# The token MLP in three float32r terms, with up and down products interleaved

**Trace summary.** The page is one execution under the profiler, slowest core; times in us unless marked ns, Lnnn a source line. Parts: engine busy times, 40 slices in busy tenths (PEclk is TensorE's granted clock), DMA queues, the critical chain, the costliest instruction groups (busy, mean ns, idle before and its releaser), DMA issues. The chain is left out here.

```text
span 4578.3 us, 78805 instructions
## 1 busy us (share of the span) xinstructions
PE 4153.1 (91%) x21924; PEld 2847.3 (62%) x21924; DVE 2922.0 (64%) x6361; ACT 1757.8 (38%) x3345; POOL 1726.6 (38%) x2014
## 2 busy tenths in 40 slices
PE   2998799899989968999999999999988999999999
PEld 1665665566556646666666666666665666666666
DVE  4443422222222227777777777777777999999998
ACT  0222112221222115555555555555554444444444
POOL 5440144443444343333333333333333443444343
PEclk8555899999999989999999999999999999999999
DMA  2221100100010000010000000000001111111111
GB/s 76 62 62 51 28 28 28 37 27 27 27 37 27 23 20 28 28 31 28 29 29 29 30 27 31 27 31 27 31 26 40 46 46 45 45 46 47 45 45 41
DMA packets 190668, 164.74 MB, mean 36 GB/s; under 512 B 36241, under 2 KB 187794, under 8 KB 190610
## 3 DMA queue, kind: packets, MB, share of 16 engines
q1 hardware_dynamic: 181138, 153.83, 10.9%
q0 software_dynamic: 4096, 4.20, 0.5%
q10 hardware_dynamic: 5376, 5.97, 0.4%
HBM read 96.82 MB, written 67.11 MB: 36 GB/s over the span
## 5 line engine op out<-in xcount | busy, mean ns | idle before, releaser
L1347 PE MATMUL ps_gu<-w_gu,ff_xqt 128*128 128x352 f32 x2048 | 641.4, 466 | 0.9 <-ACT ff_xqt L1306 0.9
L1347 PEld LDWEIGHTS ps_gu<-w_gu,ff_xqt 128*128 128x128 f32 x2048 | 380.4, 191 | 203.8 <-issue 3.0
L918 POOL TENSOR_SCALAR_AFFINE_SELECT at_probs<-at_probs 128x2048 f32<-128x2048 f32 x128 | 256.6, 2005 | 625.8 <-ACT at_probs L987 625.8
L762 DVE TENSOR_TENSOR x<-ps_y,xb 128x1024 f32<-128x1024 f32 x32 | 39.2, 1225 | 687.7 <-PE ps_y L722 687.7
L722 PE MATMUL ps_y<-w,hid 128*128 128x256 f32 x2048 | 474.8, 395 | 0.8 <-ACT hid L672 0.8
L1003 PE MATMUL ps_tr<-ident,at_stack 128*128 128x128 f32 x3072 | 433.6, 277 | 35.6 <-ACT at_qt L931 31.9
L705 PE MATMUL ps_h<-x1t,w 128*128 128x512 f32 x1024 | 449.3, 597 | 0.0
L722 PEld LDWEIGHTS ps_y<-w,hid 128*128 128x128 f32 x2048 | 407.7, 201 | 61.2 <-ACT hid L672 1.6
L1003 PEld LDWEIGHTS ps_tr<-ident,at_stack 128*128 128x128 f32 x3072 | 342.9, 141 | 106.2 <-ACT at_qt L931 55.2
L1373 PE MATMUL ps_dn<-w_dn,ff_hqt 128*128 128x256 f32 (+1 forms) x1536 | 379.2, 389 | 1.9 <-ACT ff_hqt L1330 1.9
L1144 DVE TENSOR_REDUCE at_neg_max<-ps_s 128x8 f32<-128x1024 f32 x256 | 313.4, 1224 | 104.8 <-PE ps_s L1060 103.4
(11 more groups left out here) (203 smaller groups left out, 8124.0 us busy)
## 6 DMA issues: line engine op xcount, KB each, us to landing
residual<-emb SPq DMA_DIRECT2D x128, 128.0 KB, 1.7
res_in<-residual SPq DMA_DIRECT2D x32, 512.0 KB, 4.3
mixed<-h_out SPq DMA_DIRECT2D x32, 512.0 KB, 3.2
at_h_in<-mixed SPq DMA_DIRECT2D x128, 128.0 KB, 2.0
at_h_again<-mixed SPq DMA_DIRECT2D x128, 128.0 KB, 2.2
attended<-at_h_new SPq DMA_DIRECT2D x128, 128.0 KB, 2.0
ff_h_in<-attended SPq DMA_DIRECT2D x128, 128.0 KB, 2.0
ff_h_again<-attended SPq DMA_DIRECT2D x128, 128.0 KB, 2.1
```

The source lines that it names most:

```text
L918: nc.gpsimd.affine_select(out=probs[s][:, :, :], in_=probs[s][:, :, :], compare_op=ALU.is_ge, fill=0.0, base=0, pattern=[[0, N_HEAD], [1, ...
L1347: last = nc.tensor.matmul(ps_gu[:, n, 0:HALF], xqt[s][:, k, :], w_gu[:, k, n * HALF:(n + 1) * HALF], start=(k == 0), stop=(k == HALVES - 1))
```

**Old kernel.**

| | before |
|---|---|
| median of 3 runs | 4580.62 us (4579.75 to 4581.84) |
| the profiled execution, its own time | 4580.04 us |
| its span in the profile | 4578.3 us |
| TensorE busy over the span | 4153.1 us (91%) |
| VectorE, ScalarE, GpSimd busy | 2922.0, 1757.8, 1726.6 us |
| 700 to 1600 us (token MLP): TensorE, VectorE, ScalarE, GpSimd busy | 813.7, 217.6, 184.6, 386.3 us |
| granted TensorE clock, 700 to 1600 us | 0.95 |

**Task.**

```python
x = xb2.transpose(0, 2, 1, 3).reshape(B, T, D)          # inverse transform of the mixed modes
x = x + residual
x = layernorm(x, ln1_g, ln1_b)                          # D = 256
h = jax.nn.gelu(x @ mlp_w1 + mlp_b1, approximate=False) # 256 -> 1024
x = x + h @ mlp_w2 + mlp_b2                             # 1024 -> 256
x = layernorm(x, ln2_g, ln2_b)
```

**Modification.** Each operand of the two MLP products is split into a high part (rounded to float32r) and a low part (the rest, again in float32r), and each product becomes three: high x high, high x low, low x high. The weights are split in the setup. The low part of the hidden layer comes from a second Gelu that ScalarE writes back into the PSUM buffer, from which VectorE subtracts the high part; the low part of x comes likewise from the transposes in PSUM. Up block m and down block m-2 take turns on TensorE, with the hidden layer in four slots in place of eight blocks. The first norm's scale is multiplied into the up weights and its bias into the up bias; the transposes take the plain normalised x, and GpSimd computes only the residual (two passes in place of three). The sum with the residual stays in PSUM. The feed-forward weights are written to DRAM in the setup and read back at the start of the attention stage. TensorE's part, and what feeds it:

```diff
                sp.wait_ge(loaded_embed, 16 * EMBED)
+                sp.wait_ge(w_evacuated, TILES)
+                sp.wait_ge(pads_set, 1)
+                sp.dma_start(kept_gu, w_gu_t[:, :, :]).then_inc(w_kept, 16)
+                sp.dma_start(kept_dn, w_dn_t[:, :, :]).then_inc(w_kept, 16)
+                sp.wait_ge(w_kept, 32)
...
+                act.wait_ge(loaded_mlp, 16 * MLP_LOADS)
+                for k in range(HALVES):
+                    nc.scalar.activation(w1h[:, k, :], w1[:, k, :], ACT.Copy, scale=ln1_col[:, 0, k:k + 1]).then_inc(mlp_high, 1)
+                nc.scalar.copy(w2h[:, :, :], w2[:, :, :]).then_inc(mlp_high, 1)
...
+                dve.wait_ge(mlp_high, HALVES + 1)
+                dve.wait_ge(loaded_mlp, 16 * MLP_LOADS)
+                for k in range(HALVES):
+                    v.scalar_tensor_tensor(out=w1l[:, k, :], in0=w1[:, k, :], scalar=ln1_col[:, 0, k:k + 1],
+                                           in1=w1h[:, k, :].bitcast(F32), op0=ALU.mult, op1=ALU.subtract)
+                v.tensor_tensor(w2l[:, :, :], w2[:, :, :], w2h[:, :, :].bitcast(F32), ALU.subtract)
+                v.tensor_tensor(b12[:, :], ln1_b[:, :], b2[:, :], ALU.add)
+                dve.wait_ge(shifted, 1)
+                v.tensor_tensor(b1g[:, :], b1[:, :], ps_b[:, :], ALU.add)
...
+                pe.wait_ge(loaded_mlp, 16 * MLP_LOADS)
+                for m in range(HIDT):
+                    for k in range(HALVES):
+                        last = nc.tensor.matmul(ps_b[:, m:m + 1], w1[:, k, m * P:(m + 1) * P], ln1_col[:, 1, k:k + 1],
+                                                start=(k == 0), stop=(k == HALVES - 1))
+                last.then_inc(shifted, 1)
...
-                def scale1(i, s):
+                def residual1(i, s):
                     pool.wait_ge(tm_n1, i + 1)
-                    nc.gpsimd.tensor_tensor(y1[:, :, :], y1[:, :, :], bcast_seq(ln1_g), ALU.mult).then_inc(tm_g1, 1)
+                    after(pool, tm_x2, i - 1)
+                    nc.gpsimd.tensor_tensor(xb[s][:, :, :], y1[:, :, :], bcast_seq(ln1_g), ALU.mult).then_inc(tm_g1, 1)
                     pool.wait_ge(tm_g1, i + 1)
-                    after(pool, tm_x2, i - 1)
-                    nc.gpsimd.tensor_tensor(xb[s][:, :, :], y1[:, :, :], bcast_seq(ln1_b), ALU.add).then_inc(tm_xb, 1)
-
-                def bias2(i, s):
-                    pool.wait_ge(tm_xb, 2 * i + 1)
-                    pool.wait_ge(tm_xt, HALVES * (i + 1))
-                    nc.gpsimd.tensor_tensor(xb[s][:, :, :], xb[s][:, :, :], bcast_seq(b2), ALU.add).then_inc(tm_xb, 1)
+                    nc.gpsimd.tensor_tensor(xb[s][:, :, :], xb[s][:, :, :], bcast_seq(b12), ALU.add).then_inc(tm_xb, 1)
 
...
-                run_steps(pool, N, [(1, norm1), (1, scale1), (0, pick), (1, bias2), (2, norm2), (2, scale2)], LAG)
+                    nc.gpsimd.tensor_tensor(h_out[s][:, :, :], x2[:, :, :], bcast_seq(ln2_b), ALU.add).then_inc(tm_out, 1)
+
+                run_steps(pool, N, [(1, norm1), (3, norm2), (1, residual1), (0, pick), (3, scale2)], LAG)
 
...
-                def gelu(i, s):
-                    after(act, tm_down, i)
-                    for m in range(HIDT):
+                def gelu(m):
+                    def fn(i, s):
                         act.wait_ge(tm_up, HIDT * i + m + 1)
-                        nc.scalar.activation(hid[:, m, :], ps_h[m % 2][:, :], ACT.Gelu, bias=b1[:, m:m + 1]).then_inc(tm_gelu, 1)
+                        after(act, tm_down, HIDT * i + m + 1 - HS)
+                        nc.scalar.activation(hidh[m % HS][:, :], ps_h[m % 2][:, :], ACT.Gelu, bias=b1g[:, m:m + 1]).then_inc(tm_high, 1)
+                        act.wait_ge(tm_high, HIDT * i + m + 1)
+                        nc.scalar.activation(ps_h[m % 2][:, :], ps_h[m % 2][:, :], ACT.Gelu, bias=b1g[:, m:m + 1]).then_inc(tm_gelu, 1)
+                    return fn
 
                 def take_x(i, s):
+                    after(act, tm_up, HIDT * (i - 1))
                     for k in range(HALVES):
                         act.wait_ge(tm_xt, HALVES * i + k + 1)
-                        after(act, tm_up, HIDT * (i - 1))
-                        nc.scalar.copy(x1t[s][:, k, :], ps_a[k][:, :]).then_inc(tm_x1t, 1)
-
-                run_steps(act, N, [(1, take_modes), (2, gelu), (1, take_x)], LAG)
+                        nc.scalar.copy(x1th[s][:, k, :], ps_a[k][:, :]).then_inc(tm_x1h, 1)
+
+                run_steps(act, N, [(2, gelu(0)), (1, take_modes), (2, gelu(1)), (2, gelu(2)), (2, gelu(3)), (2, gelu(4)),
+                                   (2, gelu(5)), (1, take_x), (2, gelu(6)), (2, gelu(7))], LAG)
...
+                def up(m):
+                    def fn(i, s):
+                        if m == 0:
+                            pe.wait_ge(tm_x1h, HALVES * (i + 1))
+                            pe.wait_ge(tm_x1l, HALVES * (i + 1))
+                        after(pe, tm_low, HIDT * i + m - 1)
+                        cols = slice(m * P, (m + 1) * P)
+                        for k in range(HALVES):
+                            nc.tensor.matmul(ps_h[m % 2][:, :], w1h[:, k, cols], x1th[s][:, k, :], start=(k == 0), stop=False)
+                            nc.tensor.matmul(ps_h[m % 2][:, :], w1h[:, k, cols], x1tl[s][:, k, :], start=False, stop=False)
+                            last = nc.tensor.matmul(ps_h[m % 2][:, :], w1l[:, k, cols], x1th[s][:, k, :],
+                                                    start=False, stop=(k == HALVES - 1))
+                        last.then_inc(tm_up, 1)
+                    return fn
+
+                def down(m):
+                    def fn(i, s):
+                        pe.wait_ge(tm_high, HIDT * i + m + 1)
+                        pe.wait_ge(tm_low, HIDT * i + m + 1)
+                        if m == 0:
+                            after(pe, tm_x2, i)
+                        for b in range(SEQS):
+                            tok = slice(b * P, (b + 1) * P)
+                            nc.tensor.matmul(y_of(b), hidh[m % HS][:, tok], w2h[:, m, :], start=(m == 0 and b % 2 == 0), stop=False, skip_group_check=True)
+                            nc.tensor.matmul(y_of(b), hidh[m % HS][:, tok], w2l[:, m, :], start=False, stop=False, skip_group_check=True)
+                            last = nc.tensor.matmul(y_of(b), hidl[m % HS][:, tok], w2h[:, m, :],
+                                                    start=False, stop=(m == HIDT - 1), skip_group_check=True)
+                        last.then_inc(tm_down, 1)
+                    return fn
+
+                run_steps(pe, N, [(2, up(0)), (3, down(6)), (1, turn_modes), (2, up(1)), (3, down(7)), (1, inverse),
+                                  (2, up(2)), (2, down(0)), (2, up(3)), (2, down(1)), (2, up(4)), (2, down(2)),
+                                  (2, up(5)), (2, down(3)), (1, turn_x), (2, up(6)), (2, down(4)), (2, up(7)), (2, down(5))], LAG)
...
+                def low(m):
+                    def fn(i, s):
+                        dve.wait_ge(tm_high, HIDT * i + m + 1)
+                        dve.wait_ge(tm_gelu, HIDT * i + m + 1)
+                        after(dve, tm_down, HIDT * i + m + 1 - HS)
+                        nc.vector.tensor_tensor(hidl[m % HS][:, :], ps_h[m % 2][:, :], hidh[m % HS][:, :].bitcast(F32),
+                                                ALU.subtract).then_inc(tm_low, 1)
+                    return fn
+
+                def low_x(i, s):
+                    after(dve, tm_up, HIDT * (i - 1))
+                    for k in range(HALVES):
+                        dve.wait_ge(tm_x1h, HALVES * i + k + 1)
+                        nc.vector.tensor_tensor(x1tl[s][:, k, :], ps_a[k][:, :], x1th[s][:, k, :].bitcast(F32), ALU.subtract).then_inc(tm_x1l, 1)
 
...
-                run_steps(dve, N, [(1, first), (2, second)], LAG)
+                    statistics(i, lambda b: x2[:, b, :], stats2, tm_st2, mv2, tm_mv2, tm_rs2)
+
+                def second_norm(i, s):
+                    dve.wait_ge(tm_mv2, i + 1)
+                    dve.wait_ge(tm_rs2, 2 * (i + 1))
+                    for b in range(SEQS):
+                        last = nc.vector.tensor_scalar(x2[:, b, :], x2[:, b, :], mv2[:, b, 0:1], rs2[:, b:b + 1], ALU.subtract, ALU.mult)
+                    last.then_inc(tm_n2, 1)
+
+                run_steps(dve, N, [(3, low(7)), (2, low(0)), (2, low(1)), (3, second), (1, first), (2, low(2)), (3, second_stats),
+                                   (2, low(3)), (1, first_norm), (2, low(4)), (3, second_norm), (2, low(5)), (1, low_x), (2, low(6))], LAG)
...
+                act.dma_start(w_gu[:, :, :], kept_gu).then_inc(ff_weights, 16)
+                act.dma_start(w_dn[:, :, :], kept_dn).then_inc(ff_weights, 16)
```

(128 more changed lines are left out.)

10 lines of the change are left out of this document (4 added, 6 removed).

**Estimate beforehand.** TensorE was taken to set the token MLP's pace: 11.5 + 15.4 + 2.7 + 0.5 gives about 30.1 us a turn, 4.5 less, 145 us over 32 turns; less about 14 us setup, net about 130. Predicted 4450 us, between 4390 and 4530.

**After the run.** The edit saved 5.8% of the run time.

The kernel after takes 4313.81 us (4313.15 to 4314.56, four runs) against 4581.23 us for the kernel before in the same comparison: 0.9417 of it, 95% interval 0.94 to 0.9433, or 267 us less. It is faster, and by about twice what was forecast.

What follows compares the result with a forecast made beforehand.

Steps and rivals of the forecast that it cites:

- the price of a float32r record with 256 columns: Token MLP down products: 0.16 us between starts in a long stream, from four attention scores products; range 0.16 to 0.205 us.
- up, 48 records: Token MLP up products, 512 columns: 48 records in place of 32, at 0.24 us each, 11.5 us a turn.
- down, 96 records: Token MLP down products, 256 columns: 96 records in place of 64, at 0.16 us each, 15.4 us a turn.
- transposes and inverse: Rest of TensorE's turn in the token MLP: transposes and the inverse transform, 2.7 us.
- waits left: New short waits of TensorE in a token MLP turn: 0.5 us.
- setup, once: Splitting the weights and storing 2.2 MB of later weights at the setup block's end; the store about 14 us.
- the wait for GpSimd goes: Token MLP transposes of x: the new order hides the 3.12 us wait for xb, most of the 4.5 us saved a turn.
- the chain of a PSUM buffer lies behind other products: Token MLP: with up and down products interleaved, a buffer's two Gelus and a subtraction are covered; no size given.
- said to have room: Token MLP: VectorE's subtractions are of like size to ScalarE's Gelus, 11 us in a turn of 30.
- The stated danger: Token MLP records at 0.205 us (256 columns) and 0.32 (512): turn 38 us, kernel about 4690 us; slower overall 0.09.

**Why the prediction was wrong.**

The direction was right, the size was not: 131 us less were forecast, 267 us less measured, below the range. The step that failed is the price of a float32r record with 256 columns: 0.16 us in the sum, 0.118 us in the kernel. The main cause of the outcome has two parts of like size. The wait of TensorE for GpSimd, with the stretches at half clock that go with it, is worth 139 us: the kernel before went from 4580.5 to 4441.4 us when its transposes took the plain normalised rows, ahead of GpSimd's scale and bias, and the up products left these two out. The other 127 us come from the float32r terms and the interleaving together, and neither gives them without the other: the new order with float32 products took 4431.0 us, the three terms in the old order 4431.0 us, both together 4313.8 us. In turns of the stage: 34.92 us before, 30.55 without the wait, 29.91 with the order alone, 30.15 with the terms alone (both of these also without the wait), 26.38 after.

Step by step:

| term of a turn | forecast, us | measured, us |
|---|---|---|
| the turn before | 34.65 | 34.92 |
| up, 48 records | 11.5 | 11.2 |
| down, 96 records | 15.4 | 11.3 |
| transposes and inverse | 2.7 | 2.8 |
| waits left | 0.5 | 1.3 |
| the turn after | 30.1 | 26.38 |
| setup, once | 14 | 3.7 |

(The measured terms add up to 26.6 us. A turn in mid-stage lasts 26.7 us; the mean of 26.38 us includes the shorter turns at the stage's end.)

- **The price of a float32r record with 256 columns failed.** It was taken as 0.16 us, from four scores products in the attention stage of the kernel before: their four weight loads span 0.64 us, a quarter of which is 0.16, and the four products themselves 0.82 us, a quarter of which, 0.205, was the upper bound. Records start 0.118 us apart in the kernel after, and 32 more of them with 16 of 512 columns lengthened a turn by 5.99 us, where these prices, less the wait that vanished, give 6.2 us. At 96 records the error is 4.0 us a turn, 129 us in 32 turns, nearly the whole shortfall of 136 us; the other terms were each off by less and nearly cancel. The trace of the kernel before held the right price. Its timeline at those four products shows it, cut to single records, TensorE first, then its weight loads:

```profile
2008.97 0.38 PE L1055 MATMUL ps_s<-causal_neg,ident_bf 128*128 128x512 bf16 x1
2009.00 0.47 PE L1060 MATMUL ps_s<-at_kt_diag,at_qt 128*128 128x256 f32 x1
...
2008.98 0.19 PEld L1060 LDWEIGHTS ps_s<-at_kt_diag,at_qt 128*128 128x128 f32 x1
...
2009.19 0.19 PEld L1060 LDWEIGHTS ps_s<-at_kt_diag,at_qt 128*128 128x128 f32 x1
...
2009.43 0.19 PEld L1060 LDWEIGHTS ps_s<-at_kt_diag,at_qt 128*128 128x128 f32 x1
```

  The first of the four products starts 0.03 us behind a bfloat16 product of 512 columns and is 0.47 us long, as it stands in line behind it. The other three end 0.82 - 0.47 = 0.35 us later, 0.117 us each. The loads are the same: the second starts 0.21 us behind the first, the fourth 0.24 us behind the second, so 0.12 us apart, and the span of the four holds the whole 0.19 us of the last. Dividing the span of a short group by its count put the neighbour's time and the length of the last record into the price.
  The Trainium skill, TensorE: Matmul & The Clock Gate, section Back-to-back issue gap, has an isolated gap of columns / 2.4 + 2.5 ns at full clock: an estimate by it is 109 ns for 256 columns and 216 ns for 512. The rows of the kernel after show 118 and 233 ns, 8% more. The same section has about 131 ns a product in a sustained stream of 512 columns; here the stream runs at 233 ns, and the measurement decides.
- **That the wait for GpSimd goes held; that it is most of the gain, and that the new order hides it, did not.** The wait went in the old order too, once the transposes no longer needed GpSimd's passes, and was worth 139 of the 267 us. It is taking the plain normalised rows that removes it, which the kernel after can do because the scale and the bias are folded into the weights and their bias. No run has the new order with transposes that still wait for GpSimd, so what the order alone would hide is not shown.
- **The clock was not in the sum.** The kernel before had 10.2 us of each 105.8 us of the stage at 1.2 GHz. With the wait removed the granted clock is 1.00 in the whole stage; that is worth about 1.25 us a turn, 40 us. The turn before was read with such a stretch in it and the turn after was added up from prices at full clock, so this gain stood in the forecast unnamed and is no part of the shortfall. The stretch had also spoiled a base: the down products' 14.86 us, from which 0.232 us for a float32 record was taken. The two turns ahead of it in the timeline of the kernel before, TensorE, show it:

```profile
1128.47 1.09 PE L714 MATMUL ps_a<-ident,xb 128*128 128x128 f32 x8 [3.07 <-POOL xb L638]
1129.39 13.98 PE L722 MATMUL ps_y<-w,hid 128*128 128x256 f32 x64
...
1162.23 1.96 PE L714 MATMUL ps_a<-ident,xb 128*128 128x128 f32 x8 [3.11 <-POOL xb L638]
1163.98 16.07 PE L722 MATMUL ps_y<-w,hid 128*128 128x256 f32 x64
```

  Each time the engine comes out of a wait of 3.1 us. In the first turn it goes on at full clock, in the second the transposes take 1.96 in place of 1.09 us and the same 64 records 16.07 in place of 13.98 us.
- **That the chain of a PSUM buffer lies behind other products held, and needs the interleaving.** With the old order and three terms TensorE waited 3.9 us a turn for the subtraction. With the new order one wait is left, 1.3 us a turn where 0.5 was forecast, some 27 us more in all: the low part of the sixth hidden block comes late from VectorE (see the last section). VectorE, which was said to have room, is busy three quarters of the time.
- **The setup cost was too high by 10 us, and stood in the wrong place.** 14 us were scaled up from 512 KB in 3.2 us, at the end of the setup; the 2.2 MB landed in two transfers within 6.6 us of their issue, at 82.3 us, while GpSimd's gathers went on to 95.7 us. The embedding began 3.7 us later because one copy of GpSimd's took 4.57 in place of 0.19 us beside VectorE's splitting of the weights; that is read from the timeline and was not tried in a run.
- **The stated danger did not come.** A turn of 38 us needed records of 0.205 and 0.32 us; they are 0.118 and 0.233 us. (The 4690 us given for it is such turns alone, without the 14 us of setup.)

**What to carry to other kernels.**

Price an instruction that is pipelined by the distance of the starts in a long stream, or, in a short group, by the ends behind its first record; a short group's span divided by its count charges it with the work in front of it and with its drain. When a product is split into more, cheaper terms, see that the time of what empties PSUM is covered too: here neither the terms nor the order moved the time by more than 11 us beyond the lost wait, and together they gave 127 us. Before that, ask whether the engine that sets the pace waits at all for an elementwise pass that can be folded into weights: without that wait, and with scale and bias left out, the kernel took 139 us less here.

**What the runs showed of the hardware that was not expected.**

**Half clock from one wait a turn.** The kernel before had one wait of 3.1 us in each turn of 35 us, with TensorE busy nearly all the rest, and its granted clock fell to 1.2 GHz in two of three turns, 10.2 us in each 105.8 us: at 1161.38 us, 0.85 us before the end of one wait, and at 1198.93 us, 0.08 us behind the next. Without that wait the clock stayed at 2.4 GHz. Three terms in the old order idled more, 3.9 us a turn, but in four waits of at most 1.2 us, and kept 2.4 GHz through the whole stage. So the sum of the idle time does not tell these two kernels apart; whether the length of the single wait does is not shown, as their records differ too.

**A VectorE pass three to six times as long beside GpSimd.** The norms' passes over 256 elements took 0.41 us each in the kernel before, where none of the 256 ran beside a GpSimd instruction. In the kernel after the second norm has 128: the 39 that ran beside none took 0.40 to 0.41 us, the other 89 took 1.16 to 2.56 us. Its timeline:

```profile
1017.67 2.42 POOL L692 TENSOR_TENSOR xb<-y,ln_g 128x1024 f32<-128x1024 f32 x1 [1.12 <-DVE y L827]
1018.10 6.05 DVE L860 TENSOR_SCALAR x<-x,mv,rs 128x256 f32<-128x256 f32 x4
...
1020.17 2.40 POOL L694 TENSOR_TENSOR xb<-xb,b 128x1024 f32<-128x1024 f32 x1
1022.51 1.16 POOL L680 COPY modes<-spectrum 128x512 f32 x1
...
1024.08 0.68 DVE L835 TENSOR_TENSOR hidl<-ps_h,hidh 128x512 fp32r<-128x512 f32 x1
```

The first pass runs from 1018.10 to 1020.24 us, 0.15 us past the end of GpSimd's first pass, and the four together last until GpSimd's work pauses, 6.05 us. The subtraction behind them comes at 1024.08 us, and the up block that needs it waits 1.23 us. The Trainium skill, SBUF — State Buffer, section SBUF: two separate sides, says that VectorE and GpSimd share a pair of ports under an exclusive lock: a GpSimd instruction, or a VectorE one in a two-port mode or (against a GpSimd one that reads SBUF) with two SBUF inputs, that starts first holds it for its whole length, and the other is blocked. The trace agrees in what it shows, 2.14 us against 0.41 us and an end just behind GpSimd's; in which mode VectorE's passes ran, no row shows. That this overlap is what leaves the 1.3 us wait is read from the timeline and was not tried in a run.
